# One round of a fused attention and expert kernel reordered: product M·xn, turn of the second norm, exponentials, round 0

## What was changed

In each round of the first stage, TensorE's list now has turn_e(0, 0) ahead of the product with woutT, and M·xn between turn_e(0, 1) and the first add_g. The turn of the second norm's result comes after turn_e(1, 0) and goes into the banks of K (p_k) and not of p_chan. ScalarE runs the two exponentials one after the other, and moves x1T after the first quarter of E; VectorE takes all four maxima before the mask of the context, and takes the statistics of image t + 2 in two parts around the low part of xn. In round 0 the scaling of the expert weights and the product of the shifts with Wo move to the round ahead of it (t = -1), and the weights' shift comes right behind K. For the last three images ScalarE norms 4 of 8 chunks, where it was 5. The diff, cut to its core:

```diff
@@ -214,7 +214,7 @@
...
-            return 5 if isinstance(image, int) and image >= IMAGES - 3 else 3
+            return 4 if isinstance(image, int) and image >= IMAGES - 3 else 3
@@ -361,6 +361,8 @@
...
                     k_half(t, p, 1)
+                if at(t, 0):
+                    shift_weights()
                 if c:
@@ -379,20 +381,17 @@
...
                     turn_xn2(t)
+                if b:
+                    turn_e(t, 0, 0)
                 if c:
...
                     mm.then_inc(y_done, 1)
-                if b:
-                    turn_e(t, 0, 0)
                 if at(t, IMAGES):
...
                     layer1(0, 0, 0)
-                if at(t, 0):
-                    pe.wait_ge(expert_w, 6 * 16)
-                    shifts_through_wo()
                 if s:
@@ -414,16 +413,14 @@
...
                     mm.then_inc(wT_done, 1)
-                if b:
+                if at(t, 0):
                     turn_e(t, 0, 1)
-                    if d:
-                        turn_xn2(t)
                 if at(t, -1):
...
                     pe.wait_ge(cols_done, 1)
+                    spread_scales(p_late, S2)
                     spread_scales(p_chan, S1)
-                    spread_scales(p_late, S2)
                 if a:
@@ -432,18 +429,16 @@
...
                     turn(p_tok, lambda n: xnT[q][:, n, :]).then_inc(xnt_done, 1)
-                if b:
-                    if c:
-                        pe.wait_ge(m_lo_done, t)
-                    add_g(t, p, 0, 0)
-                    turn_e(t, 1, 0)
-                    add_g(t, p, 0, 1)
-                if at(t, 0):
-                    shift_weights()
+                if b and not at(t, 0):
+                    turn_e(t, 0, 1)
+                if at(t, -1):
+                    pe.wait_ge(scaled, 1)
+                    shifts_through_wo()
                 if c:
                     pe.wait_ge(m_lo_done, t)
-                    if d:
+                    if d and not b:
                         pe.wait_ge(xn2_moved, t - 2)
@@ -456,6 +451,11 @@
...
                 if b:
+                    add_g(t, p, 0, 0)
+                    turn_e(t, 1, 0)
+                    if d:
+                        turn_xn2(t)
+                    add_g(t, p, 0, 1)
                     turn_e(t, 1, 1)
@@ -464,9 +464,14 @@
...
                 pe.wait_ge(norm2_last, t - 2)
-                pe.wait_ge(copy2_done, t - 2 if isinstance(t, int) and t >= IMAGES else t - 1)
                 wait(pe, xn2_moved, t - 3)
-                turn(p_chan, lambda n: xn2T[:, n, :]).then_inc(xn2t_done, 1)
+                if isinstance(t, int) and t >= IMAGES:
+                    dst = p_chan
+                else:
+                    dst = p_k
+                    if not at(t, IMAGES - 1) and not at(t, IMAGES - 2):
+                        pe.wait_ge(copy1_done, t + 3)
+                turn(dst, lambda n: xn2T[:, n, :]).then_inc(xn2t_done, 1)
@@ -505,9 +510,10 @@
...
                     pe.wait_ge(xn_lo_done, t + 1)
-                    pe.wait_ge(copy1_done, min(t + 2, IMAGES) if isinstance(t, int) else t + 2)
-                    if at(t, IMAGES - 1):
-                        pe.wait_ge(exp_done, 2 * t - 1)
+                    if isinstance(t, int) and t <= 3:
+                        pe.wait_ge(copy1_done, t + 2)
+                    else:
+                        pe.wait_ge(xn2_moved, t - 3)
                 for n in range(2):
@@ -519,8 +525,6 @@
...
                     pe.wait_ge(exp_done, 2 * t + j + 1)
-                if isinstance(t, int) and t == j == h == 0:
-                    pe.wait_ge(scaled, 2)
                 wait(pe, e_moved, 4 * t + 2 * j + h)
@@ -642,6 +646,8 @@
...
                     exp_half(t, p, 0)
+                    exp_half(t, p, 1)
+                    move_e(t, 0, 0)
                 if f:
@@ -652,10 +658,7 @@
...
                 if d and not b:
-                    xn2_out(t, q)
-                if b:
-                    move_e(t, 0, 0)
-                    exp_half(t, p, 1)
+                    xn2_out(t, q, p_chan)
                 if c:
@@ -671,18 +674,18 @@
...
                     nc.scalar.copy(wkT_hi[:], p_chan[:, 0:LATENT]).then_inc(wk_hi_done, 1)
-                if d and b:
-                    xn2_out(t, q)
-                if at(t, IMAGES - 1):
-                    act.wait_ge(xs_loaded[0], 16)
-                    nc.scalar.copy(xs_hi[0][:], xs_in[0][:]).then_inc(xs_hi_done, 1)
                 if a:
...
                     nc.scalar.copy(xn_hi[q][:], p_tok).then_inc(xn_hi_done, 1)
+                if at(t, IMAGES - 1):
+                    act.wait_ge(xs_loaded[0], 16)
+                    nc.scalar.copy(xs_hi[0][:], xs_in[0][:]).then_inc(xs_hi_done, 1)
                 if b:
                     move_e(t, 1, 0)
+                    if d:
+                        xn2_out(t, q, p_k)
                     move_e(t, 1, 1)
@@ -700,12 +703,12 @@
...
-            def xn2_out(t, q):
+            def xn2_out(t, q, src):
...
                     act.wait_ge(xn2_stored[q], 8 * t - 24 - 8 * q)
-                nc.scalar.activation(xn2[q][:], p_chan, ACT.Copy, bias=1.0).then_inc(xn2_moved, 1)
+                nc.scalar.activation(xn2[q][:], src, ACT.Copy, bias=1.0).then_inc(xn2_moved, 1)
@@ -799,13 +802,17 @@
...
                     ins.then_inc(norm1_first, 1)
+                if at(t, -1):
+                    dve.wait_ge(expert_w, 6 * 16)
+                    for k, scales in ((1, p_late), (0, p_chan)):
+                        dve.wait_ge(bcast_done, 2 - k)
+                        nc.vector.tensor_tensor(flat[k], flat[k], scales, ALU.mult).then_inc(scaled, 1)
                 if at(t, IMAGES + 1):
...
                 if b:
-                    half_max(t, 0, 0)
-                    half_max(t, 0, 1)
-                    head_max(t, 0)
-                    half_max(t, 1, 0)
+                    for j in range(2):
+                        head_max(t, j)
                 if c:
@@ -813,18 +820,6 @@
...
                     ins.then_inc(ctx_moved, 1)
-                if b:
-                    half_max(t, 1, 1)
-                    head_max(t, 1)
-                if at(t, 0):
-                    dve.wait_ge(expert_w, 6 * 16)
-                    for k, scales in ((1, p_late), (0, p_chan)):
-                        dve.wait_ge(bcast_done, 2)
-                        nc.vector.tensor_tensor(flat[k], flat[k], scales, ALU.mult).then_inc(scaled, 1)
-                    dve.wait_ge(wo_t2_done, 1)
-                    nc.vector.tensor_tensor(bo_full[:], p_g[0:EXPERTS, 256:384], bo_sb[:], ALU.add).then_inc(bo_full_done, 1)
-                if c:
@@ -834,32 +829,37 @@
...
                     ins.then_inc(y_moved, 1)
-                if f:
+                if at(t, 0):
+                    dve.wait_ge(wo_t2_done, 1)
+                    nc.vector.tensor_tensor(bo_full[:], p_g[0:EXPERTS, 256:384], bo_sb[:], ALU.add).then_inc(bo_full_done, 1)
+                    dve.wait_ge(shift_done, 1)
+                    dve.wait_ge(scaled, 2)
+                    nc.vector.tensor_tensor(flat[0], flat[0], p_chan, ALU.add).then_inc(w1_shifted, 1)
+                if f and not b:
                     halves(1, x1_tokens(t - 2), t - 2)
...
                     nc.vector.tensor_tensor(mT_lo[:], p_g[:, 256:384], mT_hi[:].bitcast(F32), ALU.subtract).then_inc(m_lo_done, 1)
+                if f and b:
+                    halves(1, x1_tokens(t - 2), t - 2)
                 if f:
...
                     halves(0, xT, t + 2)
-                    statistics(0, t + 2, LN_C_EPS)
                 if a:
...
                     nc.vector.tensor_tensor(xn_lo[q][:], p_tok, xn_hi[q][:].bitcast(F32), ALU.subtract).then_inc(xn_lo_done, 1)
+                if s and not b:
+                    halves(0, xT, t + 2)
+                if s:
+                    statistics(0, t + 2, LN_C_EPS)
                 if c:
...
                                                    op0=ALU.add, op1=ALU.add).then_inc(x1_done, 1)
-                if s and not b:
-                    halves(0, xT, t + 2)
-                    statistics(0, t + 2, LN_C_EPS)
-                if at(t, 0):
-                    dve.wait_ge(shift_done, 1)
-                    dve.wait_ge(scaled, 2)
-                    nc.vector.tensor_tensor(flat[0], flat[0], p_chan, ALU.add).then_inc(w1_shifted, 1)
                 if at(t, 1):
@@ -895,13 +895,11 @@
...
-            def half_max(t, j, n):
-                dve.wait_ge(k_done, 4 * t + 2 * j + n + 1)
-                nc.vector.tensor_reduce(rawmax[:, j, n:n + 1], k_out[j][:, BANK * n:BANK * (n + 1)], AX.X, ALU.max).then_inc(max_done, 1)
...
+                for n in range(2):
+                    dve.wait_ge(k_done, 4 * t + 2 * j + n + 1)
+                    nc.vector.tensor_reduce(rawmax[:, j, n:n + 1], k_out[j][:, BANK * n:BANK * (n + 1)], AX.X, ALU.max).then_inc(max_done, 1)
                 dve.wait_ge(max_done, 4 * t + 2 * j + 2)
```

## What the kernel has to compute

```python
# x: (16 images, 128 channels, 32 x 32 pixels), all float32
def conv(net):                                   # linear attention, 8 heads of 32
    q, k, v = split(einsum('bchw,oc->bohw', net, w_qkv))
    k = softmax(k, axis=pixels)
    context = einsum('bhdn,bhen->bhde', k, v)
    out = einsum('bhde,bhdn->bhen', context, q)
    return einsum('blhw,cl->bchw', out, w_out) + b_out
def ffn(x):                                      # 8 experts, three layers each
    w = softmax(mean(x, axis=0) @ Wr + br)
    h = relu(bn1(einsum('bfd,edh->bfeh', x, W1) + b1))
    h = relu(bn2(einsum('bfeh,ehk->bfek', h, W2) + b2))
    return einsum('bfed,fe->bfd', einsum('bfeh,ehd->bfed', h, Wo) + bo, w)
x = x + conv(layernorm_over_channels(x))
t = tokens(x)
x = t + ffn(layernorm_over_channels(t))          # given back as images
```

## The kernel as it stood

| | before |
|---|---|
| time, median of 3 | 853.09 us |
| profiled execution, its own time | 852.81 us |
| its span | 851.0 us |
| TensorE matmul (PE) busy | 793.5 us (93%) |
| VectorE (DVE) busy | 529.5 us (62%) |
| ScalarE (ACT) busy | 439.6 us (52%) |
| GpSimd (POOL) busy | 577.9 us (68%) |
| PE in the chain of work that ended last | 60% |
| second stage alone, line 548, in that chain | 59% |

### One profiled run, no edit

One profiled execution on the slowest core, in us unless ns is written; L12 is line 12 of the kernel. 1 busy time (PEld: TensorE's weight loads), 2 busy tenths in 40 slices (PEclk: granted clock), 3 DMA queues, 4 the chain that ended last, 5 costly groups with the idle time before them and its releaser, 6 DMA issues.

```text
span 851.0 us, 12740 instructions
## 1 busy us (share of the span) xinstructions
PE 793.5 (93%) x4186; PEld 668.5 (79%) x4186; DVE 529.5 (62%) x999; ACT 439.6 (52%) x563; POOL 577.9 (68%) x494
## 2 busy tenths in 40 slices
PE   5789899899898778999999999999999999999997
PEld 4678788788788666888888888888888888888885
DVE  4477777677676344666566566566566565665664
ACT  2355666656566455455455455455454554554542
POOL 5337776776774616867777766777776677777665
PEclk9899999999999989999999999999999999999999
DMA  7122343243333216012011011010110110210100
GB/s 231 50 75 100 116 141 130 110 148 123 123 123 126 99 52 223 0 75 75 1 74 74 0 74 52 22 74 25 49 74 0 74 74 0 74 74 0 49 25 25
DMA packets 22107, 64.52 MB, mean 76 GB/s; under 512 B 2608, under 2 KB 6840, under 8 KB 22080
## 3 DMA queue, kind: packets, MB, share of 16 engines
q1 hardware_dynamic: 22080, 64.19, 20.8%
HBM read 38.98 MB, written 25.20 MB: 75 GB/s over the span
## 4 chain that ended last, share of the span: by engine, by line
PE 60%; DMA 1%; ACT 1%; POOL 1%; DVE 0%; SPq 0%; issue 0%; POOLq 0%; DVEq 0%
PE psum L548 59%; DMA x_res<-x_scratch 1%; POOL xn_lo L1047 1%; PE psum L500 0%; SPq L326 0%; POOLq L83 0%; POOL x_res L1078 0%; ACT h_hi L728 0%; DMA route_scratch<-routeT 0%; PE psum L604 0%; DVE x_res L987 0%; DVE w_raw L930 0%; ACT xn2T L692 0%; ACT xn_hi L740 0%; ACT routeT L760 0%
## 5 line engine op out<-in xcount | busy, mean ns | idle before, releaser
L914 DVE SCALAR_TENSOR_TENSOR h_lo<-psum,h_hi 128x1024 fp32r<-128x1024 f32 x128 | 156.8, 1225 | 208.5 <-ACT h_hi L728 208.5
L728 ACT ACTIVATE h_hi<-psum 128x1024 fp32r<-128x1024 f32 x128 | 131.3, 1026 | 256.4 <-PE psum L548 256.4
L1047 POOL TENSOR_TENSOR h_lo<-w_raw,h_hi 128x1024 fp32r<-128x1024 f32 x64 | 154.2, 2410 | 53.2 <-ACT h_hi L740 53.2
L548 PE MATMUL psum<-h_hi,w_hi 128*128 128x512 f32 x384 | 119.9, 394 | 2.6 <-DVE w_raw L930 1.4
L930 DVE SCALAR_TENSOR_TENSOR w_raw<-psum,minus_t,route_all 128x1024 f32<-128x1024 f32 x94 | 119.9, 1275 | 1.3 <-DMA route_all<-route_scratch 1.3
L548 PE MATMUL psum<-h_hi,w_lo 128*128 128x512 f32 x384 | 120.1, 394 | 0.0
L548 PE MATMUL psum<-h_lo,w_hi 128*128 128x512 f32 x384 | 118.8, 390 | 0.0
L1047 POOL TENSOR_TENSOR xn_lo<-w_raw,xn_hi 128x1024 fp32r<-128x1024 f32 x32 | 78.1, 2439 | 51.5 <-ACT xn_hi L740 51.5
L1047 POOL TENSOR_TENSOR xn_lo<-feat_most,xn_hi 128x1024 fp32r<-128x1024 f32 x32 | 77.3, 2416 | 50.9 <-ACT xn_hi L740 50.9
L1026 POOL TENSOR_TENSOR ln<-ln,const 128x8 f32<-128x8 f32 x32 | 52.5, 1641 | 59.4 <-DVE ln L896 59.4
L548 PEld LDWEIGHTS psum<-h_hi,w_hi 128*128 128x128 f32 x384 | 72.0, 189 | 18.4 <-issue 2.2
(11 more groups left out here) (146 smaller groups left out, 1449.8 us busy)
## 6 DMA issues: line engine op xcount, KB each, us to landing
route_all<-in_x SPq DMA_DIRECT2D x16, 512.0 KB, 3.9
x_res<-in_x SPq DMA_DIRECT2D x16, 512.0 KB, 3.3
x_scratch<-x_res SPq DMA_DIRECT2D x16, 512.0 KB, 2.8
xn_scratch<-xn SPq DMA_DIRECT2D x16, 512.0 KB, 2.6
xs_in<-xn_scratch SPq DMA_DIRECT2D x16, 512.0 KB, 4.6
x_res<-x_scratch SPq DMA_DIRECT2D x16, 512.0 KB, 3.2
out<-x_res SPq DMA_DIRECT2D x15, 512.0 KB, 2.6
route_all<-route_scratch SPq DMA_DIRECT2D x6, 512.0 KB, 6.6
```

What stands on the lines that cost most here:

```text
L548: mm = pe.matmul(dst[:, px], w[:, which, e, :], part[:, px], start=first and w is w_hi and part is hi, stop=last and part is lo, skip_grou ...
L728: nc.scalar.activation(h1_hi[r][:], z1[r], ACT.Relu).then_inc(h1_hi_done, 1)
L914: nc.vector.scalar_tensor_tensor(out=h1_lo[r][:], in0=z1[r], scalar=0.0, in1=h1_hi[r][:].bitcast(F32), op0=ALU.max, op1=ALU.subtract).then ...
L1047: nc.gpsimd.tensor_tensor(h2_lo[r][:], h2w[r], h2_hi[r][:].bitcast(F32), ALU.subtract).then_inc(h2_lo_done, 1)
```

## On the chip

The edit saved 3.9% of the run time.

With the change the kernel takes 819.62 us (median of four runs, 818.99 to 822.31); the kernel before, run four times beside it, takes 853.09 us. The ratio is 0.9613, with a 95% interval of 0.9591 to 0.9636, so 33.5 us less. The profiled execution's span is 818.0 us, against 851.0 us. TensorE is busy for 791.9 us of it, against 793.5 us: its work is the same, and 31.4 of the 33.0 us that left the span are idle time (57.5 us before, 26.1 us after).

A forecast was written before the change was run, and what follows sets the result against it. TensorE was taken to bound the first stage, where the change acts. Gains of 19 us (rounds) + 6 (round 0) - 1 (new waits at the end) = 24 us gave about 829 us, range 822 to 840.

The forecast's parts named there:

- the rounds: First stage, 14 full rounds: each gets 1.35 us shorter, 19 us in all.
- round 0: First stage's round 0: the 4.7 us scaling wait goes, about two thirds of Wo's 3.58 us product fits ahead; 6 us.
- the end: End of the first stage: hands on what is won, less 1 us for new waits there.
- Main cause: First stage: M·xn ahead of the first add_g removes TensorE's 1.65 us wait for ScalarE's move, 14 times, 23.0 us.
- The length of a round: Full first-stage round: 16.26 us falls to about 14.9, not 14.62, as mask and second exponential leave some tenths.
- The way to end slower: M·xn waits for M's low part, turn holds next K: 2.4 us a round, about 857 us; slower chance 0.04.

## Afterwards

### Why the prediction was wrong

The prediction said 829 us, 822 to 840; the time was 819.62 us. It was wrong in size, not in direction: it expected 24 us and the two traces differ by 33.0 us. All three terms of its sum were too small: the rounds by 3.2 us, round 0 by 2.5 us and the end by 3.2 us.

**Main cause.** It was named rightly. M·xn, the product of the attention matrix M with the normed image xn, stood too late in TensorE's list. The cast of the next image's xn_hi, whose buffer M·xn reads, idled for it on ScalarE and held up the moves of E (the exponentials) behind it, so that TensorE waited 1.65 us in each of 14 rounds, 23.0 us in all. After the change that wait is gone. With all of the change kept and only M·xn put back, the wait returned in full (23.0 us, 14 times) and the kernel took 852.18 us, against 854.36 us of the kernel before run beside it. The prediction did not see that the place alone is not enough. With M·xn moved alone the kernel took 841.28 us, because M·xn then waited 0.9 us in each full round for its banks, which the turned second norm still held. The change avoids that by turning the norm later and in the banks of K; which of these two does it was not tested.

**The length of a round.** This is the step that failed. The prediction counted the new order, with the mask of the context behind all maxima and the second exponential ahead of the high part of M, as a cost of some tenths: rounds of 14.9 us, and 14 times 1.35 us, or 19 us, won. Rounds 4 to 14 came out at 14.55 to 14.65 us, all but one of them matmuls without a gap, and rounds 1 to 14 gave 1.98 + 20.25 = 22.2 us. With the exponentials (and the mask) put back as they were, rounds 4 to 14 took 15.1 to 15.25 us and the kernel 825.05 us. So having them together is no cost but a gain of 0.45 us a round on average: the turn of xn, now due earlier, otherwise waits for the second exponential, which still reads the banks that it writes. Round 3 alone stayed longer, at 15.55 us (16.27 before), with a wait of 0.56 us for the first exponential.

**Round 0.** The prediction took 6 us: 4.7 us of waiting and a part of the product of the shifts with Wo, less a delay of K. Its 23.18 us for the round counted 0.47 us ahead of K; from the start of K it was 22.71 us, and it became 13.64 us. With the start of K 0.54 us later, the stretch up to round 1 gave 9.07 - 0.54 = 8.5 us. The product was priced at its old 3.58 us, of which two thirds were to fit ahead of K. But that was its price at half the clock, behind the idle time. At full clock it takes 1.91 us and all of it fits: it ended 0.38 us before K started. The low clock also left the rest of the round, worth up to 0.8 us. With round 0 alone reordered the kernel took 844.52 us against 854.36 us beside it, and 8.3 us of that stood ahead of round 1.

**The end.** The prediction took 1 us off for new waits from round 15 on. That stretch became 2.24 us shorter: its idle time fell by 3.9 us (20.0 to 16.2) and its busy time rose by 1.6 us (563.3 to 564.9). Of this, 0.4 us is the chunk of the last norms that left ScalarE: with five chunks there again TensorE's wait for the move of G was 1.9 us against 1.5. The rest is not settled. The profiled executions of the seven kernels differ in this stretch by up to 4.0 us (579.96 to 583.99 us) with the same 2511 matmuls. The granted clock falls at different places in them, and these matmuls are busy 561.3 us where its mean over the run was 0.998 and 567.9 us where it was 0.984.

**The way to end slower** was a new wait for the low part of M or for K's banks. Neither came in the rounds that repeat: in a traced full round M·xn started 0.44 us after both parts of M were ready, it waited for the low part only in rounds 15 and 16 (0.9 us in all, against 0.7 us before), and K never waited for its banks.

### What to carry to other kernels

When an engine waits for a small move, follow that move's engine back through its list to the wait that holds it: here the last reader of a buffer stood at the end of another engine's round. Before moving that reader, ask which banks or buffers it writes and who empties them, and move that too. One part of such a change alone may give less than half (here 1.65% of 3.87%), and the rest without it next to nothing (0.2%). Where the work after the change fills the engine without a gap, price the round at its busy time, and do not price work at what it took behind idle time, when the clock was low.

### What the runs showed of the hardware

In round 0 of the kernel before, TensorE stood idle for 4.67 us. Its granted clock fell in that time and was 0.50 from 26 to 30 us, and 16 matmuls took 3.58 us that took 1.91 us at full clock. That this low clock made the moved product look nearly twice as dear in the profile was what I had not expected to matter.

Shorter idle times did not act alike. The 1.65 us in every full round never lowered the clock (1.00 over rounds 2 to 14), nor did the single wait of 1.9 us behind the last full round when ScalarE normed five chunks. But in the kernel after, the clock was at 0.50 from 289 to 295 us behind a wait of 1.10 us, with TensorE busy all that time. Ahead of the K of round 0 TensorE idled 2.36 us both before the change and with M·xn moved alone: in the first the clock stayed at 1.00, in the second it was 0.50 from 19 to 21 us. So the length of one idle time does not by itself tell what the clock does.

The wait of 1.10 us in the kernel after and the stretch behind it (timeline and window):

```profile
287.34 2.54 PE L621 MATMUL psum<-routeT,bo_full 8*128 8x512 f32 x4 [1.10 <-ACT route_all L767]
```

```profile
289.00:295.00 6.00, 6.00 (x14) 4.12 (x13) 2.45 (x2) 4.18 (x5) 4.29 (x2) 0.50 1.02 391
```
